# ScalarE's exponential for the weighted sum moved ahead of the projection's way out of PSUM

## The chip, the cores and the metric

One core of a Trainium2 chip runs the whole kernel. The metric is the device time of one execution in microseconds; the median of three runs of the kernel before is 3768.28 us (3767.8 to 3771.76).

## The reference

A layer of four parts on `x` (8 batches, 512 tokens, 1024 features), each with a residual: attention with 32 heads of 32, a clustered dense layer, a sigmoid attention with four bound heads, and the dense layer again. The change lies in the first.

```python
qkv = _layernorm(x) @ attn_qkvw + attn_qkvb
scores = einsum('bhqd,bhkd->bhqk', q, k) * scale      # 512 x 512 for each of 8*32 heads
probs = softmax(scores, axis=-1)
ctx = einsum('bhqk,bhkd->bhqd', probs, v)
x = x + ctx @ attn_ow + attn_ob
```

## The kernel before

The kernel is written by hand in five blocks that follow each other, with a barrier between them: weights scaled and split into a high and a low f16 part; attention up to `ctx`; the output projection with the first dense layer's selection; the dense layer with the sigmoid attention; the last dense layer. Each engine has its own list of instructions, which it runs in the written order; semaphores tie the lists together.

The attention block runs 256 heads (8 batches of 32), one head `s` per step, and each step has four parts, c = 0 to 3. Four heads make a group m (64 groups), so a group has 16 slots, k = 4 x (head in the group) + c. The engines work on different heads at the same time. In a part of step s, TensorE multiplies a quarter of the scores of head s+2 for the row maxima (`ring_ps`, L509), a quarter of the transposed scores of head s with the maxima subtracted (`st_ps`, L529), and adds a quarter of the weighted sum of head s-2 (`ctx_ps`, L546 and L549 in four pairs; inputs `ehi` and `elo`). VectorE takes maxima (L685), makes the first half of `elo` (L709) and copies the sums out (L718). ScalarE turns each half of `st_ps` (two parts, 1024 columns) into exponentials twice: once as f32 (`e32`, named `e` in the trace, L629) and once as f16 (`ehi`, L635). The low part `elo = e32 - ehi` is then made by VectorE for the first half and by GpSimd (L773) for the second. `ehi` is double-buffered over heads, so the `ehi` of head h waits for the weighted sum of head h-2 over the same half (`pv_done`).

Between these stand the projections of later groups, which share one PSUM bank, `proj_ps`. A projection is a "unit" of 24 matmuls of 512 columns, cut into four fills of six (`fills`, L568 and L578). Unit j of a group is filled in slots 5j to 5j+3: j=0 and j=1 are the Q and K projections of group m+2 ("QK"), j=2 is a V unit. A "T" unit is four transposes of a later input tile into the same bank (L599), in slot 15 of the groups that have one. When a unit is full, ScalarE copies it to `stage` (`leave`, L644 with the bias for QK, L647 for V and T), which increments `proj_free`; TensorE waits for `proj_free` before it writes the bank for the next unit. GpSimd splits `stage` into its two f16 parts (L828, L830), and SyncE's queue copies QK parts into the stacks that heads of group m+2 read.

TensorE's order in a part is: a T unit if there is one, the maxima product, the scores, the fill, in part 1 the transposed row of maxima (L519), the weighted sum:

```python
if (s, c) in turns:
    turn(turns[s, c])
max_scores(s + 2, c)
scores(s, c)
for f in fills.get((s, c), []):
    unit(*f)
if c == 1:
    max_rows(s + 1)
weighted(s - 2, c)
```

Where the leaves stand comes from this line in the loop over a group's units: `leaves[at(16 * m + 5 * j + 3)] = u`.

Of the kernel before, what the change touches and what calls it, by code (L numbers as in the profile page):

```python
# [50 lines left out]
def wait(eng, sem, value):  # L51

    if not (isinstance(value, int) and value <= 0):
        eng.wait_ge(sem, value)
# [150 lines left out]
def hybrid_layer(nc, x, qkvw, qkvb, ow, ob, bvq, bvk, bvv, fw, fb, cent, assign, out):  # L205
# [21 lines left out]
    with ExitStack() as top:  # L227
# [23 lines left out]
        with ExitStack() as p01:  # L251
# [6 lines left out]
            with ExitStack() as p0:  # L258
# [12 lines left out]
                with nc.Block() as block:  # L271
                    @block.sync
                    def _(sp):
                        w_c = qkvw.rearrange("(c p) n -> c p n", p=P)
                        for c in range(C):
                            sp.dma_start(stg[:, c, :], w_c[c, :, 0:2 * H]).then_inc(in_c[c], 16)
                        for c in range(C):
                            sp.dma_start(stgv[:, c, :], w_c[c, :, 2 * H:3 * H]).then_inc(v_in, 16)
# [71 lines left out]
            with ExitStack() as p1:  # L350
# [44 lines left out]
                def live(h):  # L395
                    return 0 <= h < TOT
# [57 lines left out]
                def xT_first(t, part, half):  # L454
                    return xnT[:, t // T, part, 4 * half:4 * half + 4, P * (t % T):P * (t % T) + P]

                def bank_first(t, half):
                    return st_ps[:, t % 2, half, :]

                with nc.Block() as block:  # L460
# [161 lines left out]
                    @block.scalar  # L622
                    def _(act):
                        def exps(h, half):
                            if not live(h):
                                return
                            act.wait_ge(st_full, 2 * h + half + 1)
                            wait(act, elo_pool if half else elo_dve, h)
                            nc.scalar.activation(e32[:, half], st_ps[:, half], ACT.Exp, scale=exp_scale[:, 0:1]).then_inc(e32_done, 1)  # L629

                        def exps_hi(h, half):
                            if not live(h):
                                return
                            wait(act, pv_done, 2 * (h - 2) + half + 1)
                            nc.scalar.activation(ehi[:, h % 2, 2 * half:2 * half + 2, :], st_ps[:, half], ACT.Exp,  # L635
                                                 scale=exp_scale[:, 0:1]).then_inc(ehi_done, 1)

                        def leave(u):
                            i = place[u]
                            act.wait_ge(proj_full, i + 1)  # L640
                            wait(act, split_done, i - 1)
                            if u[0] == "QK":
                                row = G * u[2] + u[1] % G
                                nc.scalar.activation(stage[:, i % 2], proj_ps[:], ACT.Identity,  # L644
                                                     bias=bqk[:, row:row + 1]).then_inc(proj_free, 1)
                            else:
                                nc.scalar.activation(stage[:, i % 2], proj_ps[:], ACT.Copy).then_inc(proj_free, 1)  # L647

                        def hi_first(t):
                            for half in range(2):  # L650
                                act.wait_ge(x0_turned, 2 * t + half + 1)
                                nc.scalar.activation(xT_first(t, 0, half), bank_first(t, half).rearrange("p (c n) -> p c n", c=4),
                                                     ACT.Copy).then_inc(x0_hi, 1)

                        def normalise_x(n):
                            act.wait_ge(shift_done, n + 1)
                            nc.scalar.activation(xt[:, n % 2], xt[:, n % 2], ACT.Identity, scale=rstd[:, n % 2:n % 2 + 1],
                                                 bias=shift[:, n % 2:n % 2 + 1]).then_inc(xn_done, 1)

                        for t in range(T):  # L660
                            hi_first(t)
                        for i, u in enumerate(PRO):
                            leave(u)
                            if i < 2:
                                hi_first(T + i)
                        for s in SLOTS:
                            for c in range(T):
                                if (s, c) in turns:
                                    leave(turns[s, c])
                                if c % 2:  # L670
                                    exps(s, c // 2)
                                if (s, c) in leaves:
                                    leave(leaves[(s, c)])
                                if c % 2:
                                    exps_hi(s, c // 2)
                                if (s, c) in xn_at:
                                    normalise_x(xn_at[s, c])

# [1253 lines left out]
```

## Time and profile before

| | |
|---|---|
| median of the runs | 3768.28 us |
| the profiled execution's own time | 3767.8 us |
| its span | 3766.1 us |
| TensorE busy, whole span | 3317.4 us (88%) |
| ScalarE busy, whole span | 1747.0 us (46%) |
| attention block | about 60 to 1990 us |

Busy times are sums over the span or a window. "Idle before" is the time in which the engine did nothing ahead of an instruction, with the one whose semaphore ended it. In the trace PE is TensorE's matmuls, PEld its weight loads, DVE VectorE, ACT ScalarE and POOL GpSimd. A matmul's printed duration contains the time until its last result is written, so matmuls that follow without a hole overlap in the list.

### The profile page before, as it was taken

Reading aid. Unit: us, or ns where it says so; the run is one execution under the profiler, and the core shown is the slowest. Engines: PE = TensorE matmul, PEld = TensorE weight load, DVE = VectorE, ACT = ScalarE, POOL = GpSimd, SP = SyncE. Lnnn points to the kernel's source line nnn. Section 1 sums busy time; section 2 is a strip of 40 time slices with the busy share of each in tenths; the row PEclk is TensorE's granted clock in tenths of the full one; section 3 lists DMA queues with packets and bytes.
Section 4 is the critical chain, followed back from the end, with each engine's and each line's share of the span. In section 5 each row is a group of like instructions: output and inputs, shape, how many; then the busy total and the mean of one; then the engine's idle time right before and its main releaser. Section 6 shows DMA issues by size and latency. Waiting matters only on the chain. (4 is left out here: it accounts for less than half of the span.)

```text
span 3766.1 us, 66576 instructions
## 1 busy us (share of the span) xinstructions
PE 3317.4 (88%) x25168; PEld 1744.8 (46%) x25168; DVE 2424.9 (64%) x4416; ACT 1747.0 (46%) x2240; POOL 1617.6 (43%) x1785
## 2 busy tenths in 40 slices
PE   0899999999999999999984999949887887756999
PEld 0345554555555545455542555524444454433444
DVE  8377777777777777777785666666766766653222
ACT  3267776777776767776672122202333333330000
POOL 2366666676666766766661222202332322220000
PEclk9999999999999999999995999969988989877999
DMA  4111111111111111111114544432122222114443
GB/s 167 29 40 50 46 44 50 49 41 50 45 49 48 44 52 46 42 44 41 36 37 173 185 162 166 154 129 73 71 86 74 90 91 84 62 53 177 152 154 117
DMA packets 197996, 310.93 MB, mean 83 GB/s; under 512 B 32320, under 2 KB 147008, under 8 KB 196288
## 3 DMA queue, kind: packets, MB, share of 16 engines
q1 hardware_dynamic: 193024, 290.06, 23.2%
q10 hardware_dynamic: 4608, 16.78, 1.1%
q8 instruction: 198, 3.24, 0.4%
q14 instruction: 102, 0.84, 0.1%
q0 software_dynamic: 64, 0.01, 0.0%
HBM read 151.53 MB, written 104.86 MB: 68 GB/s over the span
## 5 line engine op out<-in xcount | busy, mean ns | idle before, releaser
L685 DVE TENSOR_REDUCE nmax<-ring_ps 128x1 f32<-128x512 f32 x1024 | 686.3, 688 | 313.5 <-PE ring_ps L509 287.5
L773 POOL TENSOR_TENSOR elo<-e,ehi 128x1024 f16<-128x1024 f32 x256 | 608.4, 2376 | 531.2 <-ACT ehi L635 531.2
L568 PE MATMUL proj_ps<-xnT,wqk 128*128 128x512 f16 x3072 | 749.0, 380 | 3.3 <-DVE xnT L736 2.5
L629 ACT ACTIVATE e<-st_ps,exp_scale 128x1024 f32<-128x1024 f32 x512 | 569.7, 1113 | 351.0 <-PE st_ps L529 293.8
L635 ACT ACTIVATE ehi<-st_ps,exp_scale 128x1024 f16<-128x1024 f32 x512 | 569.2, 1112 | 126.2 <-PE ctx_ps L549 123.9
L568 PEld LDWEIGHTS proj_ps<-xnT,wqk 128*128 128x128 f16 x3072 | 298.9, 97 | 373.1 <-issue 6.2
L1418 PE MATMUL f_ps<-wm,fxT 128*128 128x512 f16 x1536 | 367.4, 396 | 44.6 <-DVE x L1629 28.5
L546 PE MATMUL ctx_ps<-v_sb,ehi 128*128 128x65 f16 x4096 | 375.0, 193 | 24.4 <-DVE sums L718 18.7
L529 PE MATMUL st_ps<-qs,ks 98*128 98x512 f16 x1024 | 391.6, 382 | 2.3 <-ACT ehi L635 2.2
L509 PE MATMUL ring_ps<-ks,qs 96*128 96x512 f16 x1024 | 389.0, 380 | 1.6 <-DVE nmax L685 1.3
L546 PEld LDWEIGHTS ctx_ps<-v_sb,ehi 128*128 128x128 f16 x4096 | 298.8, 98 | 181.8 <-DVE sums L718 71.9
L578 PE MATMUL proj_ps<-wv,xnT 128*128 128x512 f16 x1536 | 372.9, 380 | 5.7 <-ACT stage L647 4.9
L549 PE MATMUL ctx_ps<-v_sb,elo 128*128 128x33 f16 x4096 | 358.3, 180 | 0.0
L1864 PE MATMUL f_ps<-wm,xT 128*128 128x512 f16 x1536 | 333.0, 380 | 19.2 <-DVE wm L1889 19.2
L1010 PE MATMUL o_ps<-wo,cT 128*128 128x512 f16 x1536 | 343.2, 380 | 1.4 <-DVE cT L1185 1.4
L709 DVE TENSOR_TENSOR elo<-e,ehi 128x1024 f16<-128x1024 f32 x256 | 314.2, 1227 | 0.7 <-ACT ehi L635 0.7
L549 PEld LDWEIGHTS ctx_ps<-v_sb,elo 128*128 128x128 f16 x4096 | 274.9, 97 | 79.8 <-issue 2.2
L1418 PEld LDWEIGHTS f_ps<-wm,fxT 128*128 128x128 f16 x1536 | 154.6, 101 | 224.8 <-issue 44.5
L1864 PEld LDWEIGHTS f_ps<-wm,xT 128*128 128x128 f16 x1536 | 150.5, 98 | 202.1 <-DVE wm L1889 20.1
L578 PEld LDWEIGHTS proj_ps<-wv,xnT 128*128 128x128 f16 x1536 | 149.3, 97 | 191.1 <-ACT stage L647 6.4
L1010 PEld LDWEIGHTS o_ps<-wo,cT 128*128 128x128 f16 x1536 | 148.6, 98 | 169.9 <-issue 1.9
L1903 DVE SCALAR_TENSOR_TENSOR x<-f_ps,inv_f,x 128x512 f32<-128x512 f32 x64 | 48.0, 751 | 246.4 <-PE f_ps L1864 246.4
(221 smaller groups left out, 4464.6 us busy)
## 6 DMA issues: line engine op xcount, KB each, us to landing
x<-x_scratch SPq DMA_DIRECT2D x64, 512.0 KB, 4.4
qs<-qk_hl SPq DMA_DIRECT2D x768, 32.0 KB, 1.9
ks<-qk_hl SPq DMA_DIRECT2D x768, 32.0 KB, 1.9
ctx_scratch<-ctx SPq DMA_DIRECT2D x64, 256.0 KB, 2.5
ct<-ctx_scratch SPq DMA_DIRECT2D x32, 512.0 KB, 4.5
xb<-in_L_attn_a_x_dram SPq DMA_DIRECT2D x32, 512.0 KB, 4.4
x_scratch<-xb SPq DMA_DIRECT2D x32, 512.0 KB, 2.6
xT_scratch<-xT SPq DMA_DIRECT2D x32, 512.0 KB, 3.1
```

The source lines that it names most:

```text
L529: mm = pe.matmul(st_ps[:, c // 2, c % 2, :], ks[0:3 * HD + 2, h % RING, P * c:P * c + P], qs[0:3 * HD + 2, h % RING, :], start=True, stop= ...
L546: pe.matmul(ctx_v[:, t, :], ehi[:, h % 2, c, P * t:P * t + P], v_sb[:, c, hh, :], start=(c == 0 and t == 0), stop=False, skip_group_check= ...
L549: mm = pe.matmul(ctx_v[:, t, 0:HD + 1], elo[:, h % 2, c, P * t:P * t + P], v_sb[:, c, hh, 0:HD + 1], start=False, stop=(c == T - 1), skip_ ...
L568: mm = pe.matmul(proj_ps[:], wqk[:, wp, c, H * qk + P * g:H * qk + P * g + P], xnT[:, b % 2, xp, c, :], start=(n == 0), stop=(n == 23))
L578: mm = pe.matmul(proj_ps[:], xnT[:, b % 2, xp, c, P * t:P * t + P], wv[:, wp, c, S * half:S * half + S], start=(n == 0), stop=(n == 23))
L629: nc.scalar.activation(e32[:, half], st_ps[:, half], ACT.Exp, scale=exp_scale[:, 0:1]).then_inc(e32_done, 1)
L635: nc.scalar.activation(ehi[:, h % 2, 2 * half:2 * half + 2, :], st_ps[:, half], ACT.Exp, scale=exp_scale[:, 0:1]).then_inc(ehi_done, 1)
L685: dve.tensor_reduce(nmax[:, h % 2, c:c + 1], ring_ps[:, ring_max(h, c) % 2, :], AX.X, ALU.max, negate=True).then_inc(ring_free, 1)
L773: nc.gpsimd.tensor_tensor(elo[:, h % 2, 2:4, :], e32[:, 1], ehi[:, h % 2, 2:4, :], ALU.subtract).then_inc(elo_pool, 1)
L1010: mm = pe.matmul(o_ps[:, half, :], cT[:, n % 2, xp, c, :], wo[:, wp, c, 512 * half:512 * half + 512], start=(i == 0), stop=(i == 23))
L1418: mm = pe.matmul(f_ps[:, half, :], fxT[:, t % 2, xp, c, :], wm[:, wp, c, 512 * half:512 * half + 512], start=(n == 0), stop=(n == 23))
L1864: mm = pe.matmul(f_ps[:, t % 2, half, :], xT[:, t, xp, c, :], wm[:, wp, c, 512 * half:512 * half + 512], start=(n == 0), stop=(n == 23))
```

## The change

ScalarE's two exponentials of a half were two functions, with the leave of a full unit between them where a slot has both. The change joins them in one function; the leave of that slot comes after both. Nothing else is changed, and no wait is added or taken away.

```diff
@@ -627,10 +627,6 @@
                             act.wait_ge(st_full, 2 * h + half + 1)
                             wait(act, elo_pool if half else elo_dve, h)
                             nc.scalar.activation(e32[:, half], st_ps[:, half], ACT.Exp, scale=exp_scale[:, 0:1]).then_inc(e32_done, 1)
-
-                        def exps_hi(h, half):
-                            if not live(h):
-                                return
                             wait(act, pv_done, 2 * (h - 2) + half + 1)
                             nc.scalar.activation(ehi[:, h % 2, 2 * half:2 * half + 2, :], st_ps[:, half], ACT.Exp,
                                                  scale=exp_scale[:, 0:1]).then_inc(ehi_done, 1)
@@ -671,8 +667,6 @@
                                     exps(s, c // 2)
                                 if (s, c) in leaves:
                                     leave(leaves[(s, c)])
-                                if c % 2:
-                                    exps_hi(s, c // 2)
                                 if (s, c) in xn_at:
                                     normalise_x(xn_at[s, c])
```

## Rows read from the trace of the kernel before

**Rows 1.** The page: busy us, share of the span, instructions of each engine

```profile
PE 3317.4 (88%) x25168; PEld 1744.8 (46%) x25168; DVE 2424.9 (64%) x4416; ACT 1747.0 (46%) x2240; POOL 1617.6 (43%) x1785
```

**Rows 2.** Windows: length, busy us of PE, PEld, DVE, ACT, POOL; granted clock; DMA

```profile
200.00:1850.00 1650.00, 1633.08 (x14408) 830.44 (x14406) 1178.86 (x2366) 1166.53 (x1167) 1131.22 (x1210) 1.00 0.17 46
1905.00:1915.00 10.00, 7.69 (x95) 4.32 (x94) 9.70 (x20) 8.36 (x8) 7.46 (x9) 1.00 0.10 28
1925.00:1950.00 25.00, 19.89 (x203) 10.19 (x202) 21.04 (x42) 18.33 (x18) 16.50 (x18) 0.87 0.16 43
```

**Rows 3.** Waits from 200 to 1850 us: total us, times, longest us

```profile
PEld ctx_ps L546 <- DVE sums L718: 57.0, 87, 0.8
...
PE ctx_ps L546 <- DVE sums L718: 11.9, 56, 0.3
```

**Rows 4.** The line of `ehi`, whole span: who waited for it (us, times)

```profile
  PE st_ps L529: 2.2, 2
```

**Rows 5.** Groups of instructions, whole span: count, busy us, mean ns, idle before

```profile
L644 ACT ACTIVATE stage<-proj_ps,bqk 128x512 f32<-128x512 f32 x128 | 88.0, 687 | 74.5 <-PE proj_ps L568 74.5
...
L647 ACT ACTIVATE stage<-proj_ps 128x512 f32<-128x512 f32 x116 | 69.3, 597 | 38.5 <-PE proj_ps L578 28.8 <-POOL qk_hl L830 8.3
```

**Rows 6.** ScalarE by time, around slot 3: start us, us, what, idle before

```profile
1004.67 0.69 ACT L644 ACTIVATE stage<-proj_ps,bqk 128x512 f32<-128x512 f32 x1 [0.18 <-PE proj_ps L568]
1005.26 1.11 ACT L635 ACTIVATE ehi<-st_ps,exp_scale 128x1024 f16<-128x1024 f32 x1
1006.61 1.11 ACT L629 ACTIVATE e<-st_ps,exp_scale 128x1024 f32<-128x1024 f32 x1 [0.24 <-DVE elo L709]
1008.24 1.11 ACT L635 ACTIVATE ehi<-st_ps,exp_scale 128x1024 f16<-128x1024 f32 x1 [0.52 <-PE ctx_ps L549]
1009.25 1.23 ACT L657 ACTIVATE xt<-xt,shift,rstd 128x1024 f32<-128x1024 f32 x1
...
1033.33 0.69 ACT L644 ACTIVATE stage<-proj_ps,bqk 128x512 f32<-128x512 f32 x1 [0.18 <-PE proj_ps L568]
```

**Rows 7.** TensorE in order of time, the same place

```profile
1003.17 1.46 PE L568 MATMUL proj_ps<-xnT,wqk 128*128 128x512 f16 x6
...
1004.67 0.18 PE L549 MATMUL ctx_ps<-v_sb,elo 128*128 128x33 f16 x1
...
1006.11 1.46 PE L568 MATMUL proj_ps<-xnT,wqk 128*128 128x512 f16 x6
```

**Rows 8.** ScalarE in order of time, slot 13

```profile
1022.88 0.60 ACT L647 ACTIVATE stage<-proj_ps 128x512 f32<-128x512 f32 x1 [0.18 <-PE proj_ps L578]
1023.51 1.11 ACT L635 ACTIVATE ehi<-st_ps,exp_scale 128x1024 f16<-128x1024 f32 x1
```

**Rows 9.** TensorE in order of time, slots 13 to 15

```profile
1023.30 0.18 PE L549 MATMUL ctx_ps<-v_sb,elo 128*128 128x33 f16 x1
...
1023.98 0.64 PE L599 MATMUL proj_ps<-ident,xt 128*128 128x128 f32 x4
```

**Rows 10.** All engines in order of time, prologue

```profile
115.71 0.69 ACT L644 ACTIVATE stage<-proj_ps,bqk 128x512 f32<-128x512 f32 x1 [4.47 <-PE proj_ps L568]
...
116.45 5.35 PE L568 MATMUL proj_ps<-xnT,wqk 128*128 128x512 f16 x24 [0.78 <-ACT stage L644]
...
130.81 0.60 ACT L647 ACTIVATE stage<-proj_ps 128x512 f32<-128x512 f32 x1 [8.27 <-POOL qk_hl L830]
...
131.46 6.84 PE L578 MATMUL proj_ps<-wv,xnT 128*128 128x512 f16 x24 [3.51 <-ACT stage L647]
```

**Rows 11.** All engines in order of time, a V unit without a T unit

```profile
1744.12 0.60 ACT L647 ACTIVATE stage<-proj_ps 128x512 f32<-128x512 f32 x1 [0.18 <-PE proj_ps L578]
...
1746.31 1.03 PE L568 MATMUL proj_ps<-xnT,wqk 128*128 128x512 f16 x4
```

**Rows 12.** TensorE in order of time, its longest idle stretch near 1910 us

```profile
1910.66 0.38 PE L519 MATMUL ring_ps<-ident,nrow 128*2 128x128 f16 x4 [1.55 <-DVE nmax L685]
```

**Rows 13.** GpSimd in order of time: the last input of the normalisation

```profile
1002.30 0.26 POOL L801 TENSOR_SCALAR shift<-mv,rstd 128x1 f32<-128x1 f32 x1
```

## The prediction

> **What bounds the kernel now.** I read the page's totals first, then the attention stretch by windows, then its waits, then the order of single instructions around the two places that the change touches. The totals name TensorE as the busiest engine [rows 1], but a share over the whole span mixes five stages, so the reader should go to the windows: from 200 to 1850 us TensorE is busy 1633.08 of 1650 us at a granted clock of 1.00, that is its 2.4 GHz level, while ScalarE is busy 1166.53 (71%) and VectorE 1178.86 (71%) [rows 2]. The stretch is bound by TensorE, which runs its own written order without holes. ScalarE has slack, and nothing about its busy time matters; what matters is when TensorE waits for it. The waits say that in this stretch TensorE never waited for a leave of `proj_ps`. The one wait it does have is for VectorE's copy of the sums: 11.9 us on the matmul side and 57.0 us on the weight-load side [rows 3]. Nor does it wait for `ehi`: over the whole span the scores waited 2.2 us in all for it [rows 4].
>
> **What the change does to the order.** No instruction is added or removed. In an odd slot ScalarE now runs `e`, `leave`, `ehi`; afterwards it runs `e`, `ehi`, `leave`. An even slot has no exponentials and does not change, and a leave of a `T` unit stands ahead of `e` and does not change. So by the written positions `5j+3` the leave of unit j=0 falls in slot 3, c = 3 (changed), that of j=1 in slot 8, c = 0 (unchanged), and that of j=2 in slot 13, c = 1 (changed). Counting them: j=0 is a QK unit in the 62 groups with m+2 below 64; j=2 is a V unit in all eight groups of batches 0 to 6 and in four of batch 7, so 60 times. (QK leaves 4 + 124 = 128 and V and T leaves 4 + 60 + 52 = 116 agree with [rows 5].) The T units follow V in groups 1 to 52, at slot 15.
>
> The leave frees `proj_ps`, of which there is one buffer. Whoever next writes it waits for the leave: unit j=1 two slots later, a T unit two slots later, or the next group's unit. Behind that waiting TensorE instruction stand all later ring products, scores and weighted sums, since its order is fixed.
>
> **Place one, the QK leave in slot 3.** Before: the unit's last fill begins at 1003.17 and ends at 1004.63; `e` is done, the leave starts at 1004.67, and `ehi` follows at 1005.26 [rows 6, 7]. `ehi` needs `pv_done` of the head two back, and its last matmul starts at 1004.67 and ends at 1004.85 [rows 7]. Elsewhere `ehi` starts 0.03 to 0.04 us after such an end (1023.30 + 0.18 = 1023.48, `ehi` at 1023.51) [rows 8, 9]. So after the change `ehi` starts at 1004.89, which is 0.37 earlier. The leave is queued behind it. An instruction right behind an `ehi` starts 1.01 us after it (1008.24 to 1009.25) [rows 6], so the leave starts at 1005.90, 1.23 later than now. In the prologue, where TensorE waits for the leave itself, its next matmul starts 0.74 us after a QK leave starts (115.71 to 116.45) and 0.65 us after a V leave starts (130.81 to 131.46) [rows 10]. TensorE would therefore go on at 1005.90 + 0.74 = 1006.64 where it now starts the fill of unit j=1 at 1006.11 [rows 7]: a hole of 0.53 us. ScalarE's next `e` at 1006.61 is not made late by itself: the moved leave lets go at 1005.90 + 0.69 = 1006.59 [rows 6].
>
> **Place two, the V leave in slot 13 with a T unit behind it.** Before: the leave starts at 1022.88 and has ended at 1023.48, inside the time in which ScalarE waits for `pv_done` anyway; `ehi` starts at 1023.51 [rows 8]. Thus `ehi` gains nothing, as the row of maxima and the weighted sums stand behind the fill and end at 1023.48 [rows 9]. After the change the leave starts at 1023.51 + 1.01 = 1024.52, and the transposes, which start at 1023.98 now [rows 9], can start at 1024.52 + 0.65 = 1025.17: a hole of 1.19 us. The T unit's own leave still waits for those transposes and moves with them.
>
> **Place two without a T unit** (8 groups). The next writer is the next group's fill, 2.20 us after the leave's start (1744.12 to 1746.31) [rows 11]. The moved leave gives 0.63 + 1.01 + 0.65 = 2.29: a hole of 0.09 us.
>
> **The sum.** 62 x 0.53 = 32.9, 52 x 1.19 = 61.9, 8 x 0.09 = 0.7, together 95.5 us. Nothing is taken off: `ehi` 0.37 us earlier in 62 slots helps the subtraction on GpSimd, for which TensorE never waited. The splits on GpSimd come later by up to 1.6 us, but the stacks they feed belong to a group two ahead, and the values to a later batch or half. The profiled execution took 3767.8 us (span 3766.1), and the median of the runs is 3768.28. So 3767.8 + 95.5 = 3863.3, with 0.5 for the median 3864.
>
> **Bounds.** The restart delay is the term that is least direct. At the least TensorE starts as the leave ends, 0.05 us sooner at each of 114 holes, 6 us less. Also the matmul-side wait for the sums, 11.9 us, might be eaten by the holes: 3864 - 6 - 12 = 3846. On the high side stands the clock. The unit of 24 matmuls that ran behind a gap of 3.51 us took 6.84 us, the one behind a gap of 0.78 us 5.35 [rows 10], a difference of 1.49 us; if one in five of the 52 longer holes drops the clock, 16 us: 3880.
>
> The Trainium skill (TensorE: Matmul & The Clock Gate, section "What's actually happening") says that the throttled state is the default one and that activity releases it. By that rule a change that puts holes into a dense stream costs more than the holes. The trace agrees for the gap of 3.51 us [rows 10]. It also holds a gap of 1.55 us in a stretch whose granted clock stayed 1.00 [rows 2, 12]. By the rule the sum would be up to that of the first rival; by the rows it is the one above, and I take that.
>
> **Rivals.**
> *The clock falls too.* If each 1.19 us hole before the transposes takes the clock to its 1.2 GHz level as the 3.51 us gap did, each costs 1.49 us more: 3864 + 52 x 1.49 = 3941. For it: the granted clock is 0.87 from 1925 to 1950 us, where TensorE is busy 19.89 of 25 us (80%). Against it: from 1905 to 1915 it is busy 7.69 of 10 us, with that 1.55 us gap, at 1.00 [rows 2, 12]; and with the holes its share in the attention stretch would be about 93% (99% of 28.66 us, the time from one QK leave at 1004.67 to the next at 1033.33 [rows 6], over 28.66 + 1.72). Chance 0.07.
> *The holes replace waits that are there.* If all of TensorE's wait for the sums, 57.0 us on the load side [rows 3], went into the new holes, 3864 - 57 = 3807. Against it: that wait begins at the end of the weighted sums and passes through VectorE back to TensorE, so it moves with TensorE. It decides if the copy of the sums is late because of older work on VectorE. Chance 0.07.
> *Faster, by `ehi`.* If the chain `ehi`, `elo`, weighted sum set TensorE's pace, `ehi` 0.37 us earlier in 62 slots gives 62 x 0.37 = 23 us, and the leave must stay hidden: 3745. It decides only where TensorE waits for `ehi` or `elo`; the scores did so for 2.2 us in the whole run [rows 4]. Chance 0.03.
> *The change does nothing.* Were ScalarE to take whichever instruction is ready, a written order would not matter, and the time stays 3768. Against it: at 1008.24 ScalarE took an `ehi` for which it had sat idle, while the normalisation behind it had had its input since 1002.56 (1002.30 + 0.26) and still ran at 1009.25 [rows 6, 13]. The Trainium skill says the same (TensorE: Matmul & The Clock Gate, section "Architectural detail: the array is 16× 32×32, not 1× 128×128": ScalarE's queue is strictly first in, first out). By that rule this rival is excluded; the rows leave it 0.03.
>
> **How the numbers follow.** The forecast, both holes at full size, has 0.80. A difference under 0.2% (7.5 us) cannot be told from no change here. Slower holds the forecast and the first two rivals: 0.94, less 0.01 for cases that cancel, 0.93; faster 0.03; same 0.04. The range is that of the forecast with its bounds, 3845 to 3882: it leaves out the rivals, 0.20 at the most.
>
> **What the profile afterwards would show.** TensorE's busy time in a group stays and the group's length grows from 28.66 to some 30.4 us. `PE proj_ps L568 <- ACT stage L644` appears with about 0.5 us a time and some 60 times, and `PE proj_ps L599 <- ACT stage L647` with about 1.2 us (less the modelled tail of the matmul ahead) and 52 times. `ehi` in slot 3 waits for the weighted sums instead of following a leave. The holes in slot 5 missing would show the first step wrong; transposes that start less than 2.2 us after the V unit's end the second. A granted clock under 1.00 between 200 and 1850 us would speak for the first rival. Everything after the attention stage should keep its length.

## The result and the profile after

The kernel after the change takes 3867.43 us (median of 4 runs, 3861.1 to 3868.48) against 3768.11 (4 runs): the ratio is 1.0256, interval 1.0243 to 1.0271, or 99 us. The forecast was 3864. The profiled execution took 3863.99 us, 96.2 more than that of before.

The totals of the page after, busy us and share of the span, hardly differ from [rows 1], and the numbers of instructions are the same.

```profile
PE 3336.4 (86%) x25168; PEld 1740.8 (45%) x25168; DVE 2434.6 (63%) x4416; ACT 1739.6 (45%) x2240; POOL 1644.3 (43%) x1785
```

The window from 200 to 1850 us of the kernel after (the columns are those of [rows 2]): TensorE is busy 94% of it, not 99%, at an unchanged granted clock of 1.00.

```profile
200.00:1850.00 1650.00, 1559.11 (x13589) 782.68 (x13586) 1120.88 (x2235) 1096.00 (x1104) 1094.68 (x1150) 1.00 0.16 44
```

The last matmul of the attention block tells where the time is. First the kernel before, then after: the line of the weighted sum's second half, minimum, median and longest ns, and the first and last start.

```profile
L549 PE MATMUL ctx_ps<-v_sb,elo x4096: 177/178/220, 174.1 to 1985.3; 128*128 128x33 f16 x196
```

```profile
L549 PE MATMUL ctx_ps<-v_sb,elo x4096: 177/178/220, 173.9 to 2083.5; 128*128 128x33 f16 x196
```

The block ends 98.2 us later and starts at the same time (within 0.2 us), so all of the difference lies in it; what follows is 2 us shorter in this execution.

Who waited for whom in the same window after: total us, times, longest. TensorE now waits for the leaves, 52 times ahead of transposes and 54 times ahead of a QK fill, and its wait for the sums is about what it was in [rows 3] (55.2 us on the load side, 57.0 before).

```profile
PEld proj_ps L599 <- ACT stage L643: 59.2, 52, 1.1
PEld ctx_ps L546 <- DVE sums L712: 55.2, 79, 0.9
PE proj_ps L599 <- ACT stage L643: 53.7, 52, 1.0
PEld proj_ps L568 <- ACT stage L640: 46.0, 54, 0.9
...
PE proj_ps L568 <- ACT stage L640: 19.4, 54, 0.4
PE ctx_ps L546 <- DVE sums L712: 10.6, 41, 0.4
```

The scores do not wait for `ehi` here either (whole span; the answer to [rows 4]).

```profile
  PE st_ps L529: 0.6, 1
```

ScalarE around slot 3, after (the answer to [rows 6]): `e`, then `ehi` behind a wait for the weighted sum, then the leave 1.01 us behind `ehi`'s start. From this leave to the next group's is 30.39 us, where it was 28.66.

```profile
1050.93 1.11 ACT L629 ACTIVATE e<-st_ps,exp_scale 128x1024 f32<-128x1024 f32 x1 [1.28 <-PE st_ps L529]
1052.44 1.11 ACT L631 ACTIVATE ehi<-st_ps,exp_scale 128x1024 f16<-128x1024 f32 x1 [0.40 <-PE ctx_ps L549]
1053.45 0.68 ACT L640 ACTIVATE stage<-proj_ps,bqk 128x512 f32<-128x512 f32 x1
1054.17 1.11 ACT L629 ACTIVATE e<-st_ps,exp_scale 128x1024 f32<-128x1024 f32 x1
...
1083.84 0.68 ACT L640 ACTIVATE stage<-proj_ps,bqk 128x512 f32<-128x512 f32 x1
```

TensorE at the same place (the answer to [rows 7]). The scores of slot 5 start at 1053.45, and the fill would follow 0.22 us behind as in all other slots, but starts at 1054.19, 0.74 us after the leave's start: a hole of 0.52 us. The idle time printed, 0.36, is shorter because a matmul's own time runs into the hole.

```profile
1052.25 0.38 PE L509 MATMUL ring_ps<-ks,qs 96*128 96x512 f16 x1
...
1053.45 0.38 PE L529 MATMUL st_ps<-qs,ks 98*128 98x512 f16 x1
1054.19 1.47 PE L568 MATMUL proj_ps<-xnT,wqk 128*128 128x512 f16 x6 [0.36 <-ACT stage L640]
```

ScalarE and then TensorE in slots 13 to 15 with a T unit (the answer to [rows 8, 9]): the leave starts 1.01 us after `ehi`, and the transposes 0.64 us after the leave. From the last matmul of slot 13 listed here to the transposes it is 1.87 us (1071.38 to 1073.25), where it was 0.68 (1023.30 to 1023.98): 1.19 us more.

```profile
1071.60 1.11 ACT L631 ACTIVATE ehi<-st_ps,exp_scale 128x1024 f16<-128x1024 f32 x1 [0.82 <-PE ctx_ps L549]
1072.61 0.59 ACT L643 ACTIVATE stage<-proj_ps 128x512 f32<-128x512 f32 x1
1073.94 0.60 ACT L643 ACTIVATE stage<-proj_ps 128x512 f32<-128x512 f32 x1 [0.75 <-PE proj_ps L599]
```

```profile
1071.38 0.18 PE L549 MATMUL ctx_ps<-v_sb,elo 128*128 128x33 f16 x1
...
1072.04 0.18 PE L549 MATMUL ctx_ps<-v_sb,elo 128*128 128x33 f16 x1
1073.25 0.66 PE L599 MATMUL proj_ps<-ident,xt 128*128 128x128 f32 x4 [1.03 <-ACT stage L643]
```

### The profile page after: what moved, and what is told of

Read it like the earlier page. It is cut to its first block and busy times, and to the rows that moved or that the text cites. A ratio compares the mean times of both kernels' runs of the same rounds, so it can differ in the third digit from the quotient of the medians.

```text
span 3862.3 us, 66576 instructions
## 1 busy us (share of the span) xinstructions
PE 3336.4 (86%) x25168; PEld 1740.8 (45%) x25168; DVE 2434.6 (63%) x4416; ACT 1739.6 (45%) x2240; POOL 1644.3 (43%) x1785
## 5 line engine op out<-in xcount | busy, mean ns | idle before, releaser
L767 POOL TENSOR_TENSOR elo<-e,ehi 128x1024 f16<-128x1024 f32 x256 | 633.2, 2474 | 515.2 <-ACT ehi L631 514.9
```

What stands on the lines that cost most here:

```text
L767: nc.gpsimd.tensor_tensor(elo[:, h % 2, 2:4, :], e32[:, 1], ehi[:, h % 2, 2:4, :], ALU.subtract).then_inc(elo_pool, 1)
```

## The experiments

**One place at a time.** First the QK leave alone, then the V leave alone, is moved behind `ehi`. `e1_qk_leave_last`, on the kernel before:

```diff
                                 if c % 2:
                                     exps(s, c // 2)
-                                if (s, c) in leaves:
+                                if (s, c) in leaves and c != 3:
                                     leave(leaves[(s, c)])
                                 if c % 2:
                                     exps_hi(s, c // 2)
+                                if (s, c) in leaves and c == 3:
+                                    leave(leaves[(s, c)])
```

> Only the QK leave in slot 3 is moved behind ehi; the V leave stays ahead of it. Theory A (each moved leave opens a hole in TensorE's order at the next write of proj_ps, and the holes add up): 62 holes of 0.53 us, 33 us slower than before, about 3801 us, with granted clock 1.00. Rival B (one hole sets the pace and the other is eaten by it or by waits that are there): 0 or nearly all of the 99 us here. Rival C (the exponentials' order itself costs, by the 0.37 us that ehi moves): faster or no change.

Measured: 3806.19 us against 3766.7, ratio 1.0100 (1.0079 to 1.0122), 39 us; in its trace the attention block ends 33.8 us later than before. `e2_v_leave_last` has the same edit with c == 1 for c == 3.

> Only the V leave in slot 13 is moved behind ehi. Theory A: 52 holes of 1.19 us ahead of the transposes and 8 of 0.09, 63 us slower, about 3831 us; together with the QK part alone it gives the 99 us of the whole change. Rival B: the two parts do not add up to the whole within 5 us.

Measured: 3835.06 us, ratio 1.0183 (1.0166 to 1.0200), 68 us; the block ends 65.9 us later. The waits of the two (200 to 1850 us): each has its own wait at the size that it has in the whole change, and not the other's.

```profile
PEld proj_ps L568 <- ACT stage L644: 47.8, 56, 0.9
...
PE proj_ps L568 <- ACT stage L644: 20.2, 56, 0.4
```

```profile
PEld proj_ps L599 <- ACT stage L647: 59.3, 52, 1.1
...
PE proj_ps L599 <- ACT stage L647: 53.7, 52, 1.0
```

In the traces the parts add up: 33.8 + 65.9 = 99.7 against 98.2. The 52 groups with a T unit, which lie in the even middle of the block, show it best. From the slot-3 leave of the first to that of the group behind the last, the two parts take 27.5 and 63.6 us more than before, together 91.1, and the whole change 91.2. By the medians it is 108 against 99, 9 us apart where the expectation allowed 5; the intervals are 30 to 46, 63 to 75 and, for the whole change, 92 to 102 us, too wide to decide this. By the traces, one hole being eaten by the other is out.

**Late exponentials, leave in its place.** `e3_qk_leave_first`: in slot 3 the order is leave, `e`, `ehi`.

```diff
+                                if (s, c) in leaves and c == 3:
+                                    leave(leaves[(s, c)])
                                 if c % 2:
                                     exps(s, c // 2)
-                                if (s, c) in leaves:
+                                if (s, c) in leaves and c != 3:
                                     leave(leaves[(s, c)])
```

> In slot 3 the order is leave, e, ehi (the V leave as before the change), so e starts 1.9 us later and ehi 1.0 us later, while the leave stays where it is. Theory A (only the time at which proj_ps is freed costs): no change, 3768 us. Rival C (late exponentials cost time, as GpSimd and VectorE wait for them): 62 times up to 1.0 us, some 3830 us.

Measured: 3782.28 us, ratio 1.0043 (1.0026 to 1.0059), 15.6 us slower; the block ends 17.5 us later. Neither theory had this: no wait for the leave is there, and the cost is a quarter of the rival's. In the 52 groups with a T unit it is 0.25 us a group. The trace has a wait that was not there before, ahead of the transposed row of maxima:

```profile
PE ring_ps L519 <- DVE nmax L687: 16.2, 57, 0.6
```

The groups of instructions say why it is late. VectorE's first scaling of the maxima, 128x4 elements, from 200 to 1850 us: count, busy, mean ns; first the kernel before, then this one.

```profile
L692 DVE TENSOR_SCALAR nrow<-nmax 128x4 f16<-128x4 f32 x229 | 49.5, 216 | 7.8
```

```profile
L694 DVE TENSOR_SCALAR nrow<-nmax 128x4 f16<-128x4 f32 x227 | 105.0, 463 | 7.7
```

All engines in order of time at one such place. The scaling starts while GpSimd splits a QK unit, takes 1.17 us where 0.17 is its usual time, and ends at 1018.85, 0.03 us after GpSimd's instruction (1018.82). VectorE's later work slides, and at 1021.33 TensorE has waited 0.29 us for its maxima.

```profile
1016.97 0.61 POOL L830 CAST qk_hl<-stage 128x512 f16<-128x512 f32 x1
...
1017.66 1.16 POOL L832 TENSOR_TENSOR qk_hl<-stage,qk_hl 128x512 f16<-128x512 f32 x1
1017.68 1.17 DVE L694 TENSOR_SCALAR nrow<-nmax 128x4 f16<-128x4 f32 x1
...
1021.33 0.38 PE L519 MATMUL ring_ps<-ident,nrow 128*2 128x128 f16 x4 [0.29 <-DVE nmax L687]
```

This is no single case. In this window 145 of the 227 scalings start more than 0.02 us before the end of a running GpSimd instruction, and 144 of them finish 0.02 to 0.03 us behind that end; those that start beside an idle GpSimd take 0.17 us. In the kernel before, too, 115 scalings start under the subtraction of a QK unit, but for 0.28 us in the median and 0.46 at most, and TensorE never waited for the row there. With `ehi` 1 us late, GpSimd's `elo` and then the split behind it are late, and more of the split lies on the scaling (0.47 us in the median, up to 1.17).

**Is it the kind of VectorE instruction?** `e8_row_two_inputs` is the one above with the scaling written as a product of two tensors.

```diff
-                            dve.tensor_scalar(nrow[:, h % 2, :, 0], nmax[:, h % 2, :], 1.0 / ONES_ROW, None,
-                                              ALU.mult).then_inc(row_hi, 1)
+                            dve.tensor_tensor(nrow[:, h % 2, :, 0], nmax[:, h % 2, :], share[:], ALU.mult).then_inc(row_hi, 1)
...
+                        dve.memset(share[:], 1.0 / ONES_ROW)
```

> The kernel with the order leave, e, ehi in slot 3, which was 15.6 us slower than before, where VectorE's scaling of the maxima (one input, 128x4) had a mean of 446 ns against 219 and ended, where it was long, with a running GpSimd instruction. Here this scaling is a product of two tensors. Theory E (the one-input instruction waits until GpSimd's instruction has ended; late ehi moved GpSimd's splits onto it): its mean falls to about 0.18 us and the 15 us go, 3768 us. Rival C (the late exponentials cost by themselves): the 15 us stay.

Measured: 3785.96 us against 3769.12, ratio 1.0051 (1.0032 to 1.0069): nothing came back. The product is as long:

```profile
L695 DVE TENSOR_TENSOR nrow<-nmax,share 128x4 f16<-128x4 f32 x227 | 103.8, 457 | 7.7
```

So theory E was wrong in tying the wait to the one-input form: the two-input form waits too.

**Is it GpSimd's instruction?** `e9_first_low_copied` and `e10_before_low_copied` leave out the subtraction of the QK units' splits, with and without the order of slot 3 changed. The low part is then a copy of the whole value, so the output is not the layer's; what the runs compare is time alone.

```diff
-                            nc.gpsimd.tensor_tensor(lo, src, hi, ALU.subtract).then_inc(split_done, 1)
+                            if u[0] == "QK":
+                                nc.gpsimd.tensor_copy(lo, src).then_inc(split_done, 1)
+                            else:
+                                nc.gpsimd.tensor_tensor(lo, src, hi, ALU.subtract).then_inc(split_done, 1)
```

> The order leave, e, ehi in slot 3 again, and of the splits of QK units GpSimd leaves out the subtraction: the low part is a plain copy of the stage, so the scores are other numbers. In the traces so far VectorE's scaling of the maxima is long only while GpSimd's subtraction (two inputs, 1.16 us) runs, not while its cast runs, and ends 0.03 us after it. Theory F (that subtraction holds VectorE off SBUF): the scaling falls from a mean of 463 ns to about 180, TensorE's wait of 16 us before the row of maxima goes, and the time is that of the same kernel without the change of order, within 4 us. Rival C (late exponentials cost by themselves): it stays 15 us above that one.

> The kernel before the change with the same subtraction left out, to compare the one above with. TensorE does not wait for VectorE's scaling here, so theory F has no change, 3768 us.

Measured: 3765.72 us (ratio 0.9992, 0.9983 to 1.0002) and 3764.81 us (0.9989, 0.9980 to 0.9999) against 3768.98. With the shorter split the order leave, `e`, `ehi` costs 0.9 us by the medians instead of 15.6, less than the intervals can tell from nothing, and nothing in the traces' 52 groups with a T unit (0.2 us less). TensorE's wait ahead of the row is gone from the trace. (That the shorter split alone is 4 us faster than the kernel before was not expected and was not explained; its interval is 0.4 to 7.5 us.) The scaling's mean fell only to 286 ns, though, not to 180:

```profile
L694 DVE TENSOR_SCALAR nrow<-nmax 128x4 f16<-128x4 f32 x229 | 65.5, 286 | 7.8
```

The expectation's remark that a cast does not hold VectorE was wrong. Here the scaling starts 0.03 us into a cast and ends 0.01 us after it:

```profile
1009.23 0.62 POOL L833 CAST qk_hl<-stage 128x512 f16<-128x512 f32 x1
1009.26 0.60 DVE L694 TENSOR_SCALAR nrow<-nmax 128x4 f16<-128x4 f32 x1
```

What the trace shows is that it waits for whichever of GpSimd's splitting instructions it starts under; a cast of 0.62 us is short enough that TensorE does not feel it, a subtraction of 1.16 us behind a cast is not.

**How much of the delay is `ehi`'s wait?** In `e4_after_sum_first`, TensorE's order is changed on top of the change: the weighted sum comes ahead of the fill in slots 3 and 13.

```diff
+                                first = (s, c) in leaves and c % 2
+                                if first:
+                                    weighted(s - 2, c)
                                 for f in fills.get((s, c), []):
                                     unit(*f)
                                 if c == 1:
                                     max_rows(s + 1)
-                                weighted(s - 2, c)
+                                if not first:
+                                    weighted(s - 2, c)
```

> The changed kernel, with TensorE's weighted sum put ahead of the fill (not behind it) in slots 3 and 13. ehi then need not wait for it and starts right behind e. Theory A with the wait of ehi as the larger part of the hole: the leave starts 0.55 us after the unit's end instead of 1.27 in slot 3, and 0.50 instead of 1.68 in slot 13; holes of 0.34 and 0.23 us; TensorE's own wait for the sums in slot 4 (about 0.3 us a group) goes away too. 3768 - 62*0.31 + 62*0.34 + 52*0.23 = about 3782 us. If ehi's own 1.01 us were the whole of the hole: no gain over the changed kernel but the 19 us of the sums, about 3848 us.

Measured: 3789.62 us, ratio 1.0066 (1.0049 to 1.0083). Of the 99 us, 76 are gone with the leave still behind `ehi`. About 19 of the 76 have nothing to do with the leave: the same order in slot 3 saves them in the kernel before as well (`e5_before_sum_first`, below). The other 57 are the holes. Its waits (200 to 1850 us): the one ahead of the transposes has fallen from 59.2 us on the load side to 11.1, the one for the sums from 55.2 to 23.5.

```profile
PEld proj_ps L568 <- ACT stage L644: 37.4, 56, 0.7
...
PEld ctx_ps L546 <- DVE sums L716: 23.5, 30, 0.9
PEld proj_ps L599 <- ACT stage L647: 11.1, 52, 0.2
```

The holes were long in good part because `ehi` itself waited for a sum that stood behind the fill. Now the leave starts 0.53 us behind the unit's last fill in both slots, where it was 1.26 in slot 3 and 1.69 in slot 13. `ehi`'s own 1.01 us is not free, though: TensorE still waits for the leave in slot 3, 9.8 us on the matmul side instead of 19.4, and the 52 groups with a T unit are each 0.65 us longer than those of `e5_before_sum_first`.

The result is 8 us over what was expected. The traces place it: the block is 20.7 us longer than before the change, where 62 x 0.03 + 52 x 0.23 = 13.8 were expected, 16.9 us of it in the 52 groups with a T unit (expected 13.5) and 3.3 in the seven behind them (expected 0.2). In each of these seven TensorE has a wait of 0.19 to 0.26 us for the sums that the kernel before has not. The wait for the sums in the slot behind a T unit, which the trace shows too, was there before the change (7.2 us, now 8.4) and explains 1 us at most; the rest stays open.

**How much slack does a leave have?** `e6_pause_half` and `e7_pause_full` keep the order of before and put one more exponential ahead of the leave in slots 3 and 13, of half of `e` or all of it.

```diff
+                        def pause(h, half):
+                            if not live(h):
+                                return
+                            act.wait_ge(e32_done, 2 * h + half + 1)
+                            nc.scalar.activation(e32[:, half, 0], st_ps[:, half, 0], ACT.Exp, scale=exp_scale[:, 0:1])
...
+                                if (s, c) in leaves and c % 2:
+                                    pause(s, c // 2)
                                 if (s, c) in leaves:
```

> The kernel before the change, with one more exponential of 512 columns on ScalarE (into a part of e32 that already holds the same) ahead of the leave in slots 3 and 13, and a wait for e's end ahead of it. The leave starts 0.43 us later than before the change. Theory A (a leave may be late by 0.70 us in slot 3 and by 0.46 in slot 13 at no cost, and costs one for one beyond): no change, 3768 us. Rival D (each us of ScalarE ahead of a leave costs, with no slack): 122*0.43 = 52 us slower.

> As the one with 512 columns, but 1024: the leave starts 0.86 us later. Theory A: holes of 0.16 us in slot 3 (62) and 0.41 us in slot 13 (52): 31 us slower, about 3799 us. Rival D: 122*0.86 = 105 us slower.

Measured: 3771.74 us (ratio 1.0011, 1.0001 to 1.0020) and 3808.34 us (1.0103, 1.0084 to 1.0122), so 2.6 and 39 us. A leave 0.43 us late is free within 0.2%, twice that is not; a cost for every late us (52 and 105 us) is excluded. The full pause costs 8 us more than the 31 expected, its interval being 32 to 46. In the 52 groups with a T unit it is 31.8 us where 52 x 0.57 = 29.6 were expected; in the seven behind them 5.5 where 1.1 were, and there the scores wait for `ehi`, up to 0.5 us. The waits, first with the half pause, then with the full one: in the first, only weight loads wait a little and no matmul does; in the second the transposes are held.

```profile
PEld proj_ps L568 <- ACT stage L653: 12.0, 52, 0.2
```

```profile
PEld proj_ps L568 <- ACT stage L650: 27.4, 56, 0.5
PEld proj_ps L599 <- ACT stage L653: 18.4, 52, 0.4
PE proj_ps L599 <- ACT stage L653: 12.9, 52, 0.2
```

**A version that beats both.** `e5_before_sum_first` is the kernel before the change with the weighted sum ahead of the fill in slot 3 alone (the edit of TensorE's order above with `c == 3` for `c % 2`).

> The kernel before the change, with TensorE's weighted sum ahead of the fill in slot 3 alone. The copy of the sums by VectorE, for which TensorE waits in slot 4 (about 0.3 us of idle time a group), then runs beside the fill. Theory A (the written order around the bank sets the time): the idle time in slot 4 goes, 62*0.31 = 19 us faster, about 3749 us; the leave keeps its place and opens no hole (0.74 us after a leave's start against 0.95 us until the next fill). Rival: VectorE's other work is in the way there, or the wait moves to another slot: no change.

Measured: 3749.91 us against 3769.12, ratio 0.9948 (0.9931 to 0.9964), 19 us faster. The block ends at 1967.7 us instead of 1985.3. TensorE's wait for the sums (200 to 1850 us) falls from the 57.0 us of [rows 3] to 20.7 on the load side:

```profile
PEld ctx_ps L546 <- DVE sums L722: 20.7, 32, 0.8
...
PEld proj_ps L568 <- ACT stage L648: 10.2, 58, 0.2
...
PE ctx_ps L546 <- DVE sums L722: 7.1, 25, 0.3
```

The copy of the sums runs beside the fill, and the leave still frees the bank in time: no matmul waits for it.

## Why the prediction was right, and where it was off

*The bound.* That TensorE's written order sets the pace, and that only its waits matter, held. The wait for the sums stayed (57.0 and 55.2 us), as forecast, so that rival is out.

*Place one.* The hole was forecast at 0.53 us and measured at 0.52. The QK part alone lengthens the block by 33.8 us where 32.9 was forecast, and the 52 groups with a T unit by 0.53 us each.

*Place two with a T unit.* Forecast 1.19 us, measured 1.19. The group read for the forecast grew from 28.66 to 30.39 us, 1.73 against 1.72. Only every other group is of this length. The ones between take 29.14 us before and 30.88 or 30.95 after, 1.74 or 1.81 more; that they would grow as much as the one that was read was assumed and not looked up, and it cost little: the 52 groups grew by 91.2 us where 52 x 1.72 = 89.4 was forecast.

*Place two without a T unit.* This term was mis-sized: 0.09 us forecast, 0.45 measured. A group of this kind behind the last T unit takes 29.15 us from one QK leave to the next, where it took 28.18, and 0.52 of that is place one. The hole ahead of the fill is there in all eight (the fill starts 0.31 us behind the scores instead of 0.22), but in seven of them a second one follows. The kernel after, all engines, at one of these seven places:

```profile
1836.80 0.59 ACT L643 ACTIVATE stage<-proj_ps 128x512 f32<-128x512 f32 x1
...
1837.44 1.47 PE L568 MATMUL proj_ps<-xnT,wqk 128*128 128x512 f16 x6
...
1838.16 1.13 POOL L824 TENSOR_TENSOR v_sb<-stage,v_sb 128x512 f16<-128x512 f32 x1
...
1838.41 1.96 DVE L703 TENSOR_TENSOR elo<-e,ehi 128x1024 f16<-128x1024 f32 x1
...
1841.12 0.38 PE L519 MATMUL ring_ps<-ident,nrow 128*2 128x128 f16 x4 [0.26 <-DVE nmax L679]
```

The leave is late, so GpSimd's split of V is late and its subtraction (1838.16 to 1839.29) now lies under VectorE's `elo`, which takes 1.96 us instead of 1.22; the row of maxima then waits 0.26 us (0.25 to 0.32 in the seven). The step that failed is the prediction's "Nothing is taken off" with what it says of the splits: they come later, but their readers lie far enough ahead. It asked who reads them and not what runs beside them.

*Where the sum and the block differ.* The block grew by 98.2 us, 2.7 more than the sum of 95.5. The 52 groups with a T unit account for 91.15 (89.44 forecast) and the seven behind them for 6.77 (4.34 forecast, the difference being this second hole). The rest, the first group and the last two with the block's head and tail, grew by 0.27 where 1.68 was forecast. There the holes did in part replace other waits: near 191 us the kernel before has a wait of 1.35 us for the maxima that is not there after. The total is so near because misses of 1.7, 2.4 and -1.4 us are small and in part cancel, which is luck; that each of the two large terms holds to 3% is not.

*The restart delay*, taken from the prologue (0.74 and 0.65 us), held to 0.01 us in the middle of the stream.

*The clock.* The granted clock stayed 1.00 from 200 to 1850 us, with a gap of 1.03 us there 52 times, so this rival is out for holes of this length. The Trainium skill's rule (TensorE: Matmul & The Clock Gate, section "What's actually happening"), that activity releases the throttle, is not against this: TensorE was still busy 94% of the stretch.

*Faster by `ehi`.* The scores waited for `ehi` 0.6 us in all; `ehi` 0.37 us earlier was worth nothing. Order does matter on ScalarE: the leave followed `ehi`, and the time moved by 99 us. So "the change does nothing" is out too.

*The rest.* The median moved 99.3 us, the profiled execution 96.2 and the block 98.2. The stretch behind the block differs between the traces by a few us either way (1780.8 us from the block's last sum to the end of the span before, 1778.8 after, 1784.9 with the QK part alone). The cause of that, and with it the remaining 1 to 3 us of the median, stays open.

## What to carry to other kernels

An instruction that frees a single buffer belongs ahead of one that can itself wait: what a swap costs is the second one's wait and length, less the slack until the buffer's next writer, and each of these can be read from one trace. Read the slack per place, since the same swap cost 0.52, 1.19 and 0.09 us (0.45 with what followed from it) in three places of one loop. And where an engine off the path is moved in time, look at what it will run beside, not only at who waits for it.

## What the runs showed of the hardware that I had not expected

Three kinds of VectorE instruction on data in SBUF (the scaling, the product and `elo`), started while GpSimd runs one of the splits, are held until that one has ended: 0.17 us of scaling became up to 1.17, and `elo` 1.22 became 1.96. The two scalings shown end 0.01 and 0.03 us behind GpSimd's instruction, and 144 of the 145 that began under one in `e3_qk_leave_first` end 0.02 to 0.03 us behind it. The `elo` ends 1.08 us behind it, where alone it takes 1.22; so in both some 0.14 us of VectorE's own instruction has passed by the time it is held (0.17 - 0.03, and 1.22 - 1.08). The maxima and the copy of the sums, which read PSUM, did not stretch under GpSimd's splits: 0.69 and 0.40 us, as without them.

Not every instruction on SBUF is held. VectorE's statistics for the normalisation (one input, `xt`, in SBUF) take 0.68 to 0.69 us beside an idle GpSimd. In `e6_pause_half` 25 of them start under a split's cast and take the same:

```profile
300.76 0.63 POOL L836 CAST v_sb<-stage 128x512 f16<-128x512 f32 x1 [0.30 <-ACT stage L653]
301.07 0.69 DVE L731 BATCH_NORM_STATS2 st<-xt 128x6 f32<-128x512 f32 x1
```

The Trainium skill (SBUF — State Buffer, section "SBUF: two separate sides") states the rule: VectorE and GpSimd share a pair of ports that one instruction holds to its end, and VectorE needs it in a two-port mode or, against a GpSimd instruction that reads SBUF, with two SBUF inputs. The runs bear out the hold to the end and, for two inputs, who is held (the product, mean 457 ns, and `elo`). Of the instructions with one input, the statistics are free and the scaling waits (mean 463 ns); by the rule the scaling must then run in a two-port mode, which no run here shows directly.
